# A feed-forward stage made token-major in five steps, with the attention result normalised one stage earlier

## The chip, the cores and the metric

The kernel runs on the 8 cores of one Trainium2 chip, the same program on each. Every core reads all 16 batches and puts its own two first; it computes attention and feed-forward for all 16, because the last stage normalises over all tokens, and writes the result of its two. The metric is the time of the slowest core in microseconds (us). PE is TensorE, DVE VectorE, ACT ScalarE, POOL GpSimd, SP the engine that issues the DMAs.

## The reference

`x` is (16, 256, 128). `_layernorm` has no affine part. Cut to what matters:

```python
mod = silu(c) @ wmod                      # six rows of 128 per batch: sa, ca, ga, sb, cb, gb
h = _layernorm(x) * (1 + ca) + sa
x = x + ga * attn_ref(h, ...)
h = _layernorm(x) * (1 + cb) + sb
x = x + gb * expert_ref(h, ...)

def attn_ref(x, ...):                     # 16 heads of 64, kernelised softmax with 64 features
    attn = num / den[..., None]
    out1 = layernorm(x + attn @ Wo) * ln1_g + ln1_b
    hid = elu(out1 @ W1 + b1)             # 128 -> 512
    return layernorm(out1 + hid @ W2 + b2) * ln2_g + ln2_b
```

`expert_ref` projects `h` to queries, normalises them with the mean and variance over all 4096 tokens, looks up product keys, and mixes 1024 experts. The kernel gets these moments from one 128x129 covariance of `h`, so every batch has to pass through the feed-forward stage before the stage behind it starts.

## The kernel before

Six stages follow one another, each with instruction streams for every engine, and each begins when all engines have left the one before: `setup` (weights transposed and split), `keys_phase` (16 batches), `queries_phase` (32 tiles of 128 tokens), `ffn_phase` (16 batches of two tiles), `fold_phase`, `experts_phase`. Inside a stage `sweep` runs iterations `it`; each step of a batch has a lag, and step `X` works on batch `it - X`. Order on an engine is the order in which the body of its iteration is written. Engines meet in semaphores only.

`queries_phase` ends with the attention result added to `h` (`add_attention`, line 870), its statistics (876, 881) and the reciprocal deviation `rs1` on POOL (937, 939). ACT scales the key sums of a batch into `gs` (line 993) in the even tile in which the batch begins; PE's `make_kv` (1023) needs them in the odd one.

`ffn_phase` works channel-major (features on partitions) but for its three layernorms, which are token-major. The lags are `TURN0, FIRST, HIDDEN, SECOND, GATED, SUM2, TURN2, BACK2, COV = 0..8`. For each batch of two tiles:

- DVE normalises x1 (`normalise_x1`, 1175), PE turns it (1309), ACT applies ln1 twice, full and rounded (1268), POOL makes the low part of the split (1235).
- PE forms the first product in three passes for each of four hidden chunks (86 to 88), ACT adds b1 (1259), DVE takes the minimum with 0 (1205), ACT the exponential (1294), DVE combines to `hid` (1196).
- PE forms the second product, eight instructions for each tile (1319), and adds b2 by a product with ones (1320) and the residual in two parts by products with the identity (1321, 1322).
- DVE takes statistics and moments (1147, 1157), POOL makes the variance with epsilon and its power -1/2 (1226, 1228), DVE normalises to `xn` (1166).
- The normalised y is turned (1309), gated by ACT with one scalar per partition (1279), turned back (1365) and added to x by DVE (1182). The same statistics and normalisation follow, then a turn (1309), the modulation by ACT (1285), a turn back (1380), a copy (1290), and PE adds the batch to the covariance in `pC` (1359).

Beside this, 28 blocks of weights are turned by PE (1386) and copied by DVE (1209), two groups of four blocks in an iteration from iteration 2 on, once all six loads of SP (1411) have landed. POOL makes iotas (1241) in iterations 4 to 11. From iteration `EXPERTS` = 20 on, four rounds of product with `downT` (1395) and gelu (1299) follow, one in an iteration; they use the banks of the first product.

Of the kernel before, what the change touches and what calls it, by code (L numbers as in the profile page):

```python
# [51 lines left out]
LOW = 32  # L52

SA, CA1, GAG, GAB, SB, CB1, GB = range(7)
NV = 8

# [77 lines left out]
def setup(nc, w, io):  # L134
# [5 lines left out]
    with ExitStack() as ctx:  # L140
# [13 lines left out]
        b2 = t.sb("b2", [LOW + 1, D])  # L154
# [19 lines left out]
        highs = ["Wk", "kP0", "kP1", "Wq", "w1", "b2", "qP0", "qP1"]  # L174
# [30 lines left out]
        def _(sp):  # L205
# [3 lines left out]
            sp.wait_ge(made, 2)  # L209
# [9 lines left out]
            for row in (0, LOW):  # L219
                sp.dma_start(b2[row:row + 1, :], io["b2"].rearrange("(a d) -> a d", a=1)).then_inc(loaded_c, 16)  # L220
            for dst, src in (
# [3 lines left out]
                (w["ln1"][:, 1:2], io["ln1_b"].rearrange("(d a) -> d a", a=1)),  # L225
            ):
# [5 lines left out]
            for sem, count in ((loaded_c, 96), (loaded_k, 64), (loaded_w, 48), (loaded_late, 128)):  # L232
                sp.wait_ge(sem, count)

        @block.scalar
        def _(act):
# [12 lines left out]
            act.wait_ge(made, 8)  # L249
            A(w["identR"][:], ident[:], ACT.Copy)  # L250
            A(w["onesR"][:], w["ones"][0:LOW + 1, :], ACT.Copy)
# [11 lines left out]
            act.wait_ge(loaded_c, 96)  # L263
            high("w1", w["w1s"][0][:], w1[:])
            high("b2", w["b2s"][:], b2[:])
# [6 lines left out]
        def _(pool):  # L272
            nc.gpsimd.memset(proj[:], 0.0).then_inc(made, 1)
            nc.gpsimd.memset(b2[:], 0.0).then_inc(made, 1)
# [4 lines left out]
            pool.wait_ge(made, 6)  # L279
# [8 lines left out]
        def _(pe):  # L288
            pe.wait_ge(made, 8)
            for s in steps:  # L290
# [7 lines left out]
                elif s == "mod":  # L298
                    pe.wait_ge(c_ready, 2)
                    pe.wait_ge(loaded_c, 96)  # L300
# [25 lines left out]
        def _(dve):  # L326
# [51 lines left out]
            dve.wait_ge(loaded_c, 96)  # L378
# [3 lines left out]

            low = slice(LOW, LOW + 1)
            wait_high(dve, "b2")
            V.tensor_tensor(w["b2s"][low, :], b2[low, :], w["b2s"][low, :].bitcast(F32), SUB)


def keys_phase(nc, w, h_rows):
# [4 lines left out]
    with ExitStack() as ctx:  # L393
# [27 lines left out]
        stats, var_e, rstd = t.sem("stats"), t.sem("var_e"), t.sem("rstd")  # L421
        agg = t.sem("agg")
        nb_ready, xn_ready, xT_ready, hT_ready, h_scaled, h_ready = (t.sem(n) for n in ("nb_ready", "xn_ready", "xT_ready", "hT_ready", "h_scaled", "h_ready"))
        rows_turned, rows_kept, rows_stored = (t.sem(n) for n in ("rows_turned", "rows_kept", "rows_stored"))
        rows_loaded = [t.sem(f"rows_loaded{i}") for i in range(ROWS_KEPT)]
        kfs_ready = t.sem("kfs_ready")
# [326 lines left out]
def queries_phase(nc, w, ks_rows):  # L753


    with ExitStack() as ctx:
# [53 lines left out]
        def _(dve):  # L810
# [72 lines left out]
            def body(it, par, pair):  # L883
# [13 lines left out]
                if inside(it - 4, TILES):  # L897
                    aggregate(it - 4)
# [47 lines left out]
        def _(act):  # L946
# [29 lines left out]
            def body(it, par, pair):  # L976
# [18 lines left out]
                if par == 1 and inside(pair, BATCH):  # L995
                    keep_kv(pair, 0)
# [1054 lines left out]
```

## Time and profile before

| | us |
|---|---|
| three timed runs | 718.40, 718.79, 736.07 |
| median | 718.79 |
| profiled execution | 719.18 |
| its span on the slowest core (core 2) | 717.1 |
| spans of the eight cores | 711.5 to 717.1 |
| queries stage | from 223.7 to 467.4 |
| feed-forward stage | from 467.8 to 597.9 |

The run of 736.07 belongs to a slower state that this chip shows now and then, and is left out of comparisons. The span runs from the first to the last instruction of a core. The row of a stretch gives the busy time of each engine, the number of instructions, the granted clock of TensorE (1.00 is 2.4 GHz, 0.50 is 1.2 GHz), the share of time that the DMA engines were busy, and what they moved.

### The profile page before, as it was taken

Reading aid. Unit: us, or ns where it says so; the run is one execution under the profiler, and the core shown is the slowest. Engines: PE = TensorE matmul, PEld = TensorE weight load, DVE = VectorE, ACT = ScalarE, POOL = GpSimd, SP = SyncE. Lnnn points to the kernel's source line nnn. Section 1 sums busy time; section 2 is a strip of 40 time slices with the busy share of each in tenths; the row PEclk is TensorE's granted clock in tenths of the full one; section 3 lists DMA queues with packets and bytes.
Section 4 is the critical chain, followed back from the end, with each engine's and each line's share of the span. In section 5 each row is a group of like instructions: output and inputs, shape, how many; then the busy total and the mean of one; then the engine's idle time right before and its main releaser. Section 6 shows DMA issues by size and latency. Waiting matters only on the chain. (4 is left out here: it accounts for less than half of the span.)

```text
span 717.1 us, 12321 instructions; the slowest of 8 cores (711.5 to 717.1 us)
## 1 busy us (share of the span) xinstructions
PE 615.6 (86%) x3816; PEld 486.7 (68%) x3816; DVE 540.4 (75%) x1522; ACT 376.3 (52%) x721; POOL 485.5 (68%) x571
## 2 busy tenths in 40 slices
PE   4689999999997899999999999749999987737566
PEld 4666666666664687788778877649898876315566
DVE  2467888888874788988898889637887755699964
ACT  2446666757644565656565656346777642113320
POOL 2357777677662889999999999613776533267780
PEclk9679999999999999999999999969999999555556
DMA  7400000001001000110110110040000000000000
GB/s 194 109 16 10 15 16 8 16 9 15 7 1 63 31 30 31 60 31 30 30 58 34 31 30 31 0 133 1 1 1 1 1 2 1 1 0 0 5 5 7
DMA packets 15988, 19.15 MB, mean 27 GB/s; under 512 B 2162, under 2 KB 13108, under 8 KB 15796
## 3 DMA queue, kind: packets, MB, share of 16 engines
q1 hardware_dynamic: 15924, 18.37, 9.3%
q8 instruction: 31, 0.51, 0.3%
q14 instruction: 33, 0.27, 0.1%
HBM read 18.02 MB, written 0.34 MB: 26 GB/s over the span
## 5 line engine op out<-in xcount | busy, mean ns | idle before, releaser
L918 POOL TENSOR_TENSOR qry_weigh<-qry_qf,qry_ksb 128x512 f32<-128x512 f32 x64 | 96.8, 1512 | 0.2 <-POOL qry_wsum L922 0.2
L962 ACT ACTIVATE qry_qf<-qry_qf 128x512 f32<-128x512 f32 x64 | 40.2, 629 | 86.6 <-DVE qry_qf L851 86.5
L1062 PEld LDWEIGHTS qry_pO<-w_G,qry_qnT 128*128 128x128 f32 x512 | 62.5, 193 | 6.9 <-ACT qry_qnT L986 4.4
L1062 PE MATMUL qry_pO<-w_G,qry_qnT 128*128 128x128 f32 x512 | 63.3, 277 | 3.5 <-ACT qry_qnT L986 3.5
L580 POOL TENSOR_TENSOR key_half<-key_sq 128x256 f32<-128x256 f32 x64 | 46.7, 730 | 28.4 <-ACT key_sq L705 28.4
L922 POOL TENSOR_TENSOR qry_wsum<-qry_weigh 128x256 f32<-128x256 f32 x64 | 60.6, 947 | 5.0
L641 PE MATMUL key_pG<-key_arg,w_h 128*128 128x512 f32 x128 | 61.8, 606 | 2.3 <-ACT key_arg L711 2.3
L910 POOL TENSOR_TENSOR qry_shift<-qry_sq 128x256 f32<-128x256 f32 x64 | 46.9, 732 | 19.3 <-ACT qry_sq L956 11.6
L458 DVE TENSOR_REDUCE key_rmax<-key_pD 128x1 f32<-128x512 f32 x64 | 44.0, 687 | 20.6 <-PE key_pD L88 20.6
L863 DVE SCALAR_TENSOR_TENSOR qry_qn<-qry_qf,qry_den 128x1024 f32<-128x1024 f32 x32 | 52.0, 1623 | 1.1
L705 ACT ACTIVATE key_sq<-key_pK 128x512 f32<-128x512 f32 x64 | 37.9, 592 | 20.5 <-PE key_pK L88 18.9
L475 DVE TENSOR_TENSOR key_arg<-key_pD,key_diag 128x512 f32<-128x512 f32 x64 | 44.3, 692 | 2.2
L851 DVE TENSOR_TENSOR qry_qf<-qry_pD,qry_off 128x512 f32<-128x512 f32 x64 | 44.3, 692 | 2.2
L592 POOL TENSOR_TENSOR key_kfs<-key_arg 128x512 f32<-128x512 f32 x32 | 40.4, 1283 | 5.2 <-ACT key_arg L711 5.2
L838 DVE TENSOR_REDUCE qry_shift<-qry_pD 128x8 f32<-128x512 f32 x64 | 42.8, 669 | 0.3 <-PE qry_pD L88 0.3
L956 ACT ACTIVATE qry_sq<-qry_pK 128x512 f32<-128x512 f32 x64 | 37.9, 592 | 7.4 <-PE qry_pK L88 6.1
L722 ACT ACTIVATE w_G<-key_pG 128x512 f32<-128x512 f32 x32 | 19.2, 599 | 42.9 <-PE key_pG L641 42.9
L1023 PE MATMUL qry_pS<-w_Wvo,w_G 128*64 128x128 f32 x512 | 35.9, 283 | 6.7 <-ACT w_G L993 6.5
L711 ACT ACTIVATE key_arg<-key_arg,key_ncmax 128x1024 f32<-128x1024 f32 x32 | 36.6, 1146 | 9.2 <-DVE key_ncmax L511 9.1
L1226 POOL TENSOR_SCALAR ffn_ve<-ffn_mv 128x2 f32<-128x2 f32 x32 | 18.3, 573 | 31.8 <-DVE ffn_mv L1157 31.7
L847 DVE TENSOR_REDUCE qry_off<-qry_shift 128x8 f32<-128x264 f32 x64 | 27.0, 422 | 16.4 <-POOL qry_shift L910 14.8
L986 ACT ACTIVATE qry_qnT<-qry_pE 128x512 f32<-128x512 f32 x64 | 34.6, 596 | 6.1 <-PE qry_pE L1047 6.1
(311 smaller groups left out, 1876.2 us busy)
## 6 DMA issues: line engine op xcount, KB each, us to landing
qry_ksb<-ks_rows SPq DMA_DIRECT2D x16, 512.0 KB, 3.8
w_x<-in_L_attn_x SPq DMA_DIRECT2D x4, 512.0 KB, 8.3
key_rows<-h_rows SPq DMA_DIRECT2D x16, 128.0 KB, 3.0
w_wq<-in_L_ffn_w_q SPq DMA_DIRECT2D x1, 1024.0 KB, 9.5
w_G<-in_L_attn_Wk SPq DMA_DIRECT2D x1, 512.0 KB, 3.1
w_G<-in_L_attn_Wq SPq DMA_DIRECT2D x1, 512.0 KB, 6.5
w_G<-in_L_attn_Wv SPq DMA_DIRECT2D x1, 512.0 KB, 7.6
set_wo<-in_L_attn_Wo SPq DMA_DIRECT2D x1, 512.0 KB, 10.3
```

The lines of the kernel that those rows point to most:

```text
L458: nc.vector.tensor_reduce(rmax[:, q, 2 * j + u:2 * j + u + 1], pD[u][:], AX.X, MAX).then_inc(dash_max, 1)
L475: nc.vector.tensor_tensor(arg[:, q, j, u * 512:(u + 1) * 512].rearrange("p (h m) -> p h m", m=M), pD[u][:].rearrange("p (h m) -> p h m", m ...
L580: nc.gpsimd.tensor_tensor(half[:, u, :, :], heads[:, :, 0:DH // 2], heads[:, :, DH // 2:DH], ADD).then_inc(sq_halved, 1)
L592: nc.gpsimd.tensor_tensor(kfs[:, cols], arg[:, q, 0, cols], arg[:, q, 1, cols], ADD).then_inc(kfs_ready, 1)
L641: last = nc.tensor.matmul(pG[u][:], h[:, b, j, :], arg[:, q, j, u * 512:(u + 1) * 512], start=(j == 0), stop=(j == JT - 1))
L838: nc.vector.tensor_reduce(shift[:, u, :, DH // 2], pD[u][:].rearrange("p (h m) -> p h m", m=M), AX.X, MAX).then_inc(dash_max, 1)
L851: nc.vector.tensor_tensor(heads, pD[u][:].rearrange("p (h m) -> p h m", m=M), bc(off[:, u, :], 2, M), SUB).then_inc(arg_ready, 1)
L863: nc.vector.scalar_tensor_tensor(qn[:, n % 2, :].rearrange("p (h m) -> p h m", m=M), qf[:, n % 3, :].rearrange("p (h m) -> p h m", m=M), E ...
L910: nc.gpsimd.tensor_tensor(shift[:, u, :, 0:DH // 2], heads[:, :, 0:DH // 2], heads[:, :, DH // 2:DH], ADD).then_inc(sq_halved, 1)
L918: nc.gpsimd.tensor_tensor(weigh[:, cols], qf[:, n % 3, cols], ksb[:, b % 2, cols], MUL).then_inc(weighed, 1)
L922: nc.gpsimd.tensor_tensor(wsum[:, heads, 0:M // 2], parts[:, :, 0:M // 2], parts[:, :, M // 2:M], ADD).then_inc(w_halved, 1)
L1062: last = nc.tensor.matmul(pO[:, 0, 0:D], qnT[:, p, :], kv[:, b, p, :], start=(p == 0), stop=(p == PAIRS - 1))
```

## The change

- The feed-forward stage works token-major behind the second product. The four rows of a batch that the gating and the modulation need are turned once (four transposes), copied by ACT, stored to HBM by SP and read back per batch with all 128 partitions reading the same row (16 loads, four kept). Gating and modulation then are scalar_tensor_tensor instructions of DVE with such a row as second operand: `(y - mean) * row`, then `* rs + x`. The gate's shift row is added to x by POOL ahead of time (`add_shift`).
- Only the core's own two batches are still turned to channel-major (`turn_x2`).
- The lags become `TURN0, FIRST, SECOND, GATED, MODULATED, COV = 0..5`, and the experts' rounds start in iteration 17 instead of 20.
- The elu is written `max(min(exp(z), 1), z + 1)`: b1 + 1 replaces b1, the minimum moves into the last instruction, and the constant 1 times W2's column sums is taken off together with b2 in the residual's bias `rb`. The residual enters as one f32 product `o1b`, kept by an added ACT instruction.
- The first product is released in two halves (`f1_ready` per two chunks). Three groups of weight blocks are turned in an iteration, and each group waits for its own loads.
- The attention result of batches 0 to 13 is normalised by ACT inside the queries stage, from an offset `nb1` that DVE makes; the other two remain DVE's at the start of the feed-forward stage.
- ACT scales the key sums of the next batch in the odd tile before (`scale_sums`).
- The semaphores of the keys stage are cleared at the start of POOL's queries stream; in setup, b2 becomes one load per partition and its split is dropped.

```diff
-        TURN0, FIRST, HIDDEN, SECOND, GATED, SUM2, TURN2, BACK2, COV = 0, 1, 2, 3, 4, 5, 6, 7, 8
+        TURN0, FIRST, SECOND, GATED, MODULATED, COV = 0, 1, 2, 3, 4, 5
...
-        EXPERTS = BATCH + HIDDEN + 1
+        W_FIRST, W_EACH, W_BANKS = 2, 3, (pC, pXf)
+        EXPERTS = BATCH + FIRST
...
+            def hidden(b):
+                dve.wait_ge(e_ready, b + 1)
+                wait_free(dve, x2_ready, b)
+                V.scalar_tensor_tensor(hid[:, b % 2, :, :], ez[:, b % 2, :, :], 1.0, z[:, b % 2, :, :], MIN, MAX).then_inc(hid_ready, 1)
+            def gated(b):
+                dve.wait_ge(rstd[1], b + 1)
+                dve.wait_ge(xb_ready, b + 1)
+                wait_free(dve, xm_ready, b, per=JT, depth=1)
+                for j in range(JT):
+                    V.scalar_tensor_tensor(yc[:, j, :], pX[b % 2][:, j, :], mv[1][:, b % 2, j, 0:1], rows[:, b % ROWS_KEPT, 0, :],
+                                           SUB, MUL).then_inc(yc_ready, 1)
+                for j in range(JT):
+                    n = b * JT + j
+                    dve.wait_ge(yc_ready, n + 1)
+                    V.scalar_tensor_tensor(w["x"][:, n, :], yc[:, j, :], rs[1][:, b % 2, j:j + 1], w["x"][:, n, :], MUL, ADD).then_inc(xm_ready, 1)
+            def modulate(b):
+                dve.wait_ge(rstd[2], b + 1)
...
             def body(it, par, pair):
...
+                gather(1, it - GATED)
+                aggregate(1, it - GATED)
+                hidden(it - SECOND)
+                modulate(it - MODULATED)
+                normalise_local(it - MODULATED)
+                gated(it - GATED)
+                gather(2, it - GATED)
+                aggregate(2, it - GATED)
...
+            def add_shift(b):
+                pool.wait_ge(rows_loaded[b % ROWS_KEPT], 16 * (b // ROWS_KEPT + 1))
+                x = w["x"][:, b * JT:(b + 1) * JT, :]
+                nc.gpsimd.tensor_tensor(x, x, bc(rows[:, b % ROWS_KEPT, 1, :], 1, JT), ADD).then_inc(xb_ready, 1)
             def body(it, par, pair):
-                rsigma(2, it - SUM2)
...
-                rsigma(1, it - SECOND)
+                add_shift(it - SECOND)
+                rsigma(1, it - GATED)
+                split_o1(it - TURN0)
+                rsigma(2, it - GATED)
...
+                keep_z(it - FIRST)
+                keep_o1(it - TURN0)
+                exponential(it - FIRST)
+                keep_residual(it - TURN0)
...
+            def second(b):
+                wait_free(pe, yc_ready, b, per=JT)
+                pe.wait_ge(o1b_ready, b + 1)
                 for j in range(JT):
+                    tok = slice(j * P, (j + 1) * P)
+                    nc.tensor.matmul(pX[b % 2][:, j, :], o1b[:, b % KEPT, tok], ident[:], start=True, stop=False)
+                    if j == 0:
+                        pe.wait_ge(hid_ready, b + 1)
+                    for f in range(FC):
+                        last = nc.tensor.matmul(pX[b % 2][:, j, :], hid[:, b % 2, f, tok], w["w2"][:, f, :], start=False, stop=(f == FC - 1))
...
             def body(it, par, pair):
...
+                first(it - FIRST)
+                turn_x1(it - TURN0)
+                covariance(it - COV)
+                second(it - SECOND)
+                turn_x2(it - MODULATED)
...
+            for (dst, src), sem in zip(first_loads, loaded_first):
+                sp.dma_start(dst, src).then_inc(sem, 16)
+            sp.wait_ge(rows_kept, 1)
+            sp.dma_start(mod_rows, turned_rows[:].rearrange("b k d -> b (k d)")).then_inc(rows_stored, 16)
...
+            sp.wait_ge(rows_stored, 16)
+            for b in range(BATCH):
+                k = b % ROWS_KEPT
+                if b >= ROWS_KEPT:
+                    sp.wait_ge(h2_ready, (b - ROWS_KEPT + 1) * JT)
+                sp.dma_start(rows[:, k, :, :].rearrange("p k d -> p (k d)"), mod_rows[b:b + 1, :].broadcast_to([P, len(ROWS) * D])).then_inc(rows_loaded[k], 16)
```

In the queries stage:

```diff
+                if par == 1 and inside(pair - 3, EARLY):
+                    mean_offset(pair - 3)
...
-                if par == 0 and inside(pair, BATCH):
-                    nc.scalar.activation(gs[:, pair, :], w["G"][:, pair, :], ACT.Identity, scale=sc[:, pair:pair + 1],
-                                         bias=ehs[:, pair:pair + 1]).then_inc(gs_ready, 1)
+                if it == 0:
+                    scale_sums(0)
+                if par == 1 and inside(pair + 1, BATCH):
+                    scale_sums(pair + 1)
                 if par == 1 and inside(pair, BATCH):
                     keep_kv(pair, 0)
+                if par == 0 and inside(pair - 4, EARLY):
+                    b = pair - 4
+                    act.wait_ge(x1_offset, b + 1)
+                    for n in range(b * JT, (b + 1) * JT):
+                        nc.scalar.activation(x1_of(w, n), x1_of(w, n), ACT.Identity, scale=w["rs1"][:, n:n + 1], bias=w["nb1"][:, n:n + 1])
```

## Rows read from the trace of the kernel before

**Rows 1.** The page, its first line.

```profile
span 717.1 us, 12321 instructions; the slowest of 8 cores (711.5 to 717.1 us)
```

**Rows 2.** Busy us of each engine by stretch: queries, drain of feed-forward; then clock, DMA share, GB/s.

```profile
225.00:455.00 230.00, 213.22 (x1603) 176.55 (x1602) 199.62 (x376) 136.28 (x252) 208.68 (x215) 0.99 0.12 38
...
566.00:598.00 32.00, 27.00 (x212) 24.41 (x211) 15.81 (x60) 16.24 (x29) 9.98 (x17) 1.00 0.01 2
```

**Rows 3.** Timeline of PE's weight loads, one iteration: start us, duration, line, tiles.

```profile
515.58 0.19 PEld L86 LDWEIGHTS ffn_pF<-ffn_o1s,w_w1s_high 128*128 128x128 f32 x1 [0.65 <-POOL ffn_o1s L1235]
...
516.98 0.98 PEld L1319 LDWEIGHTS ffn_pX<-w_w,ffn_hid 128*128 128x128 f32 x8
...
518.08 0.18 PEld L1320 LDWEIGHTS ffn_pX<-w_b2s,w_onesR 33*128 33x128 f32 x1
...
518.58 0.20 PEld L1309 LDWEIGHTS ffn_pA<-w_ident,w_h 128*128 128x128 f32 x2
...
520.53 0.53 PEld L1359 LDWEIGHTS ffn_pC<-ffn_h 128*128 128x128 f32 x4
...
520.98 0.25 PEld L1365 LDWEIGHTS ffn_pY<-w_ident,ffn_yT 128*128 128x128 f32 x2
...
521.71 0.19 PEld L86 LDWEIGHTS ffn_pF<-ffn_o1s,w_w1s_high 128*128 128x128 f32 x1
```

**Rows 4.** Timeline of DVE, the same iteration and the next.

```profile
518.13 0.47 DVE L1147 BATCH_NORM_STATS2 ffn_st<-w_x 128x6 f32<-128x128 f32 x2
518.73 0.25 DVE L1157 BATCH_NORM_AGGREGATE ffn_mv<-ffn_st 128x2 f32<-128x6 f32 x2
518.90 1.19 DVE L1196 SCALAR_TENSOR_TENSOR ffn_hid<-ffn_ez,ffn_z 128x1024 f32<-128x1024 f32 x1
...
523.11 1.52 DVE L1166 TENSOR_SCALAR ffn_xn<-w_x,ffn_mv,ffn_rs 128x128 f32<-128x128 f32 x2
```

**Rows 5.** Timeline of POOL, the same.

```profile
519.07 1.09 POOL L1226 TENSOR_SCALAR ffn_ve<-ffn_mv 128x2 f32<-128x2 f32 x1 [0.65 <-DVE ffn_mv L1157]
...
520.93 0.73 POOL L1235 TENSOR_TENSOR ffn_o1s<-ffn_o1T,ffn_o1s 128x256 fp32r<-128x256 f32 x1
522.46 0.22 POOL L1226 TENSOR_SCALAR ffn_ve<-ffn_mv 128x2 f32<-128x2 f32 x1 [0.79 <-DVE ffn_mv L1157]
522.75 0.74 POOL L1228 TENSOR_TENSOR ffn_rs<-ffn_ve,w_mhalf 128x2 f32<-128x2 f32 x1
523.47 1.08 POOL L1241 IOTA w_iotaE<- 128x1024 f16 x1
```

**Rows 6.** Duration (ns, least, median, most) of DVE's nearest 128x128 instructions.

```profile
L870 DVE TENSOR_TENSOR w_h<-qry_pO,w_h x32: 258/280/292, 252.7 to 465.5; 128x128 f32<-128x128 f32 x32
...
L1166 DVE TENSOR_SCALAR ffn_xn<-w_x,ffn_mv,ffn_rs x32: 334/340/1275, 504.5 to 588.0; 128x128 f32<-128x128 f32 x32
```

**Rows 7.** Timeline of the fill and of the first products that follow.

```profile
468.47 0.20 PEld L1309 LDWEIGHTS ffn_pA<-w_ident,w_h 128*128 128x128 f32 x2 [3.23 <-DVE w_h L1175]
...
482.47 0.43 PEld L1386 LDWEIGHTS ffn_pC<-w_ident,w_krow 128*128 128x128 f32 x4 [3.94 <-DMA w_brow<-in_L_ffn_bn_beta]
...
483.61 0.34 PEld L86 LDWEIGHTS ffn_pF<-ffn_o1s,w_w1s_high 128*128 128x128 f32 x1
...
486.17 1.07 PEld L1319 LDWEIGHTS ffn_pX<-w_w,ffn_hid 128*128 128x128 f32 x8
...
496.51 0.19 PEld L86 LDWEIGHTS ffn_pF<-ffn_o1s,w_w1s_high 128*128 128x128 f32 x1
...
565.23 0.19 PEld L86 LDWEIGHTS ffn_pF<-ffn_o1s,w_w1s_high 128*128 128x128 f32 x1
```

**Rows 8.** Timeline of the drain: the experts' first product, the last gelu.

```profile
584.93 1.87 PEld L1395 LDWEIGHTS ffn_pF<-w_h2T,w_downT 128*128 128x128 f32 x16
...
596.86 1.02 ACT L1299 ACTIVATE w_act_e<-ffn_pF 128x1024 f32<-128x1024 f32 x1 [1.93 <-PE ffn_pF L1395]
```

**Rows 9.** The page's group of PE's key-value products in the queries: busy, mean ns, idle.

```profile
L1023 PE MATMUL qry_pS<-w_Wvo,w_G 128*64 128x128 f32 x512 | 35.9, 283 | 6.7 <-ACT w_G L993 6.5
```

More of the change, by code:

```diff
@@ new lines, in normalise_local @@
+            def normalise_local(b):
+                if not inside(b, LOCAL):
+                    return
+                wait_free(dve, xn_turned, b, depth=1)
+                for j in range(JT):
+                    V.tensor_scalar(xn[:, j, :], w["x"][:, b * JT + j, :], mv[2][:, b % 2, j, 0:1], rs[2][:, b % 2, j:j + 1], SUB, MUL).then_inc(xn_ready, 1)
+            def body(it, par, pair):
+                gather(1, it - GATED)
[6 more added lines that the diff above has]
+                aggregate(2, it - GATED)
@@ new lines, in first @@
+            def first(b):
+                if not inside(b, BATCH):
+                    return
+                pe.wait_ge(o1_split, b + 1)
+                for f in range(FC):
+                    if b and f % 2 == 0:
+                        pe.wait_ge(z_ready, (b - 1) * FC + f + 2)
+                    last = passes(nc, pF[:, f, :], [part[:, f * P:(f + 1) * P] for part in w["w1s"]], [part[:, b % 2, :] for part in o1s])
+                    if f % 2:
+                        last.then_inc(f1_ready, 1)
@@ new lines, in turn_x1, with covariance @@
+            def turn_x1(b):
+                if not inside(b, BATCH):
+                    return
+                if b >= EARLY:
+                    pe.wait_ge(x1_ready, (b - EARLY + 1) * JT)
+                if b:
+                    pe.wait_ge(o1b_ready, b)
+                for j in range(JT):
+                    last = nc.tensor.transpose(pA[:, j * P:(j + 1) * P], x1_of(w, b * JT + j), ident[:])
+                last.then_inc(x1_turned, 1)
+            def covariance(b):
+                if not inside(b, BATCH):
+                    return
+                pe.wait_ge(h2_ready, (b + 1) * JT)
+                if b == 0:
+                    pe.wait_ge(w_kept, NB)
+                cov = pC[:].rearrange("p k d -> p (k d)")[:, 0:D + 1]
+                for j in range(JT):
+                    last = nc.tensor.matmul(cov, h2[:, b % 2, j, 0:D], h2[:, b % 2, j, :], start=(b == 0 and j == 0), stop=(b == BATCH - 1 and j == JT - 1))
+                last.then_inc(cov_ready, 1)
@@ L1396, in body @@
                     last.then_inc(g_ready, 1)
+            for k, col in enumerate(ROWS):
+                last = nc.tensor.transpose(pC[0:BATCH, k, :], mod[:, :, col], ident[:])
+            last.then_inc(rows_turned, 1)
+            for f in range(FC):
+                last = nc.tensor.matmul(pXf[:, 0, 0:1], w["w2"][:, f, :], w["ones"][:, 0:1], start=(f == 0), stop=(f == FC - 1))
+            last.then_inc(w2_summed, 1)
             sweep(pe, BATCH, COV, body)
```

377 lines of the change are left out of this document (163 added, 214 removed).

## The prediction

> **What bounds the kernel now.** I read the page first, then the busy time by stretch, then one iteration of the feed-forward stage engine by engine in the timeline, and last the ends of that stage. The profiled execution took 719.18 us, its slowest core spans 717.1 us [rows 1], and the three timed runs have their median at 718.79. So 2.1 us lie around the span, and I work out changes of the span and subtract them from the median.
>
> The stretches [rows 2] show the stages that the change touches. From 225 to 455 us (queries) POOL is busy for 208.68 of 230 us and PE for 213.22. From 566 to 598, the drain of the feed-forward stage, PE is busy for 27.00 of 32 at clock 1.00; its steady part is read from one iteration.
>
> One steady iteration of the feed-forward stage on PE [rows 3]: the first product starts at 515.58 and again at 521.71, so the period is 6.13 us. Inside it: first product 1.40 (515.58 to 516.98), second product of one tile 1.10 for the four hidden pieces (eight instructions) and 0.50 for b2 and the two residual passes (518.08 to 518.58), twice 3.20 in all, two transposes of x1 0.17 and two of y 0.22 from 518.58 on (0.39), covariance 0.45 (520.53 to 520.98), then three pairs of transposes up to 521.71 (0.73, of which 0.07 is a wait). The sum is 6.06 of 6.13: PE is the bound, everything else waits for it. The reader should see that the drain is longer than needed for another reason: eight steps lie between a batch's first transposition and its covariance.
>
> **The feed-forward stage, PE.** Removed per iteration: the pair of transposes of y forth and the pair back, the pair of xn and the pair of h2 (four pairs at 0.22, 0.88), and per tile the 0.50 for b2 and the residual. Added: per tile one f32 product with the identity, two instructions at the 1.10/8 = 0.14 each of the second product, 0.27. New sum 1.40 + 2 x (1.10 + 0.27) + 0.22 + 0.45 = 4.8 us. That is what PE would allow.
>
> **VectorE.** Removed: normalisation of x1 (2), of x2 and of y (4), the minimum, the sum from PSUM. Added: eight scalar_tensor_tensor of 128x128. No such row exists. The nearest are a tensor_tensor of 128x128, 0.280, and a tensor_scalar of 128x128 with two per-partition operands, 0.340 [rows 6]. I take 0.32, and 0.25 from start to start in a row of them; both ends move an iteration by under 0.2 us. Per iteration: statistics to the start of the hidden combination 0.77 (518.13 to 518.90), the combination 1.19 [rows 4], modulation 1.0, gating 1.0, second statistics 0.85: 4.8 us. Also no more than PE.
>
> **POOL, and what ends last.** Per iteration: adding the shift row (as wide as the split, 0.73), two pairs of variance and power (0.22 and 0.74, 1.0 together with their gaps), the split 0.73 and in eight iterations the iota 1.08 [rows 5]. That is 3.5, or 4.6. No engine is full; the order is what counts. In the new queues POOL runs shift(b-2), rs1(b-3), split(b), rs2(b-3), and DVE runs statistics, hidden, modulate, gated, statistics. So gated waits for rs1, rs1 stands behind the shift, the shift stands behind rs2, and rs2 waits for DVE's last statistics.
>
> Two rows tell how POOL and DVE get in each other's way [rows 4, 5]. The tiny variance instruction takes 0.22 alone and 1.09 where it starts at 519.07 under DVE's hidden combination (518.90 to 520.09): it ends 0.07 after it. The other way round, DVE's normalisation of 0.34 each takes 1.52 for the pair where the iota runs (523.47 to 524.55). Both hidden and the modulation read two SBUF tensors, as do the shift and the split on POOL. Now put H at the end of the hidden combination. rs2 ends 1.1 us after DVE's last statistics, hidden starts 0.7 after them: the shift always asks under the hidden combination and waits. H + 0.65 shift done; + 1.0 rs1 done (1.65); gated's first two (PSUM and one SBUF input) to 2.2; POOL's split holds DVE's last two until 2.4, they end at 3.0; second statistics, next start at 3.83; 0.77 to the next hidden at 4.60; its 1.19 gives 5.8 us. PE's part of that ring (second product 2.6 us after H, then statistics) needs only 4.7. With the iota the shift asks 0.3 to 0.5 after H instead of at H and then shares with the modulation: 6.3 us. Iotas stand in iterations 4 to 11.
>
> The starts of the first product [rows 7] were 496.51 for batch 4 and 565.23 for batch 15: 68.7 us for eleven. New: 7 x 6.3 + 4 x 5.8 = 67.3. Gain 1.4 us only. Bounds: PE's 4.85 each gives 53.4; 7.0 in each iteration with an iota gives 72.2. I take the middle because the hold-up is shown by a row, not supposed.
>
> The Trainium skill, page SBUF — State Buffer, section Who interferes with whom, says that a VectorE instruction with two SBUF inputs holds up a GpSimd instruction that reads SBUF, "not with one that only writes it". By this rule the iota, which reads nothing, runs under the hidden combination and the iteration stays at 6.3; if the rule were wrong it would start at H and the iteration would be 7.0. No row here shows an iota under such an instruction.
>
> **Fill.** Before PE's first transposition come four transposes of the modulation rows and eight instructions for the column sums of W2, twelve in all, at most 2.56/12 = 0.21 each at the slow clock [rows 7] and narrower than those: 1.5 us; DVE's four late normalisations and ACT's copy of the rows lie beside them. Before, PE started at 468.47 on DVE [rows 7], so about 1.1 us is left. Then three groups of weight transposes instead of two stand in iteration 2, and none of them waits for the last load any more (before: 3.94 us until 482.47 [rows 7]). But iteration 2 of POOL starts with the shift of batch 0, whose rows go out and come back through HBM behind the same loads on SP's queue (one store, then 16 loads of 128 x 2 KB, each batch's four ahead of its use): landing 482 to 484 by that row. The split of batch 2 is queued behind it, and PE for that. So batch 2 starts at 485, and batch 4 at 497.9: +1.4, between 0 and +4.
>
> **Drain.** Before, from batch 15's first product (565.23) to the end of the fourth gelu (596.86 + 1.02 = 597.88) [rows 7, 8] 32.65 us; four rounds of product and gelu from 584.93 take 12.95 of it. New: the rounds start in iteration 17 instead of 20. A first product starts 2.7 after a hidden combination's end, so the next one ends 5.8 - 2.7 = 3.1 after that start and batch 15's another 5.6 later (no split any more): 8.7, second product 2.55, four rounds 12.95: 24.2. The covariance of batch 15 (modulated 18.5 after) is ready in time. Gain 8.45; with PE as the bound 10.2.
>
> **Queries and setup.** ACT scales the sums in the odd tile now, where it waits for the arguments of its exponential, and the 28 normalisations fall into the gap that the scaling leaves in the even tile. PE's 6.7 us of waits for the sums [rows 9] vanish. They buy nothing as I see it: POOL is full for 91% and PE's results are taken up later than they are there. Their price if they counted is 6 us. DVE's added offset (128x2) is hidden by its wait for POOL. The clearing of semaphores lies in POOL's idle time at the start. Setup loses a 128-wide instruction at its end, 0.3 us by [rows 6]; b2 is one slow load ahead of x in place of two short ones, and moves x by some half microsecond behind DVE's work.
>
> **Sum.** + 1.4 (fill) - 1.4 (steady) - 8.45 (drain) - 0.3 (setup) = - 8.8. Span 708.3, profiled execution 710.4, median 710.0. Its own range, 705 to 715, comes from the fill (0 to +4) and from 0.3 us either way in eleven iterations.
>
> **Rivals.**
> - PE stays the bound. For it: the sums 4.8 on PE and DVE. Against: the row of 1.09. Steady 53.4 (- 15.3), drain - 10.2, fill + 1.4, setup - 0.3: a median of 694.4. Chance 0.15.
> - The iota is held up too and runs from H on, its 1.08 ahead of the shift's 0.65: 7.0 for those seven, 72.2 instead of 67.3, 715. Chance 0.11.
> - The rows land late, say at 487: 713. Chance 0.04.
> - The queries give PE's waits back: up to 6 us, 704 to 707. Against: POOL's share. Chance 0.08.
> - The other side: PE now has gaps of 1 us in each iteration and the granted clock falls from 2.4 to 1.2 GHz, its lower level. The twelve instructions of the first product took 2.56 us at that level (483.61 to 486.17 [rows 7]) for 1.40, so PE's 4.8 become 8.8. 11 x (8.8 - 6.1) = + 30, and 740. It decides (slower by over 2%, above 733.2) from 8.2 us an iteration. Against: clock 1.00 in the drain with PE at 27 of 32 [rows 2], about the share that I expect. Chance 0.05.
> - The forecast has the rest, 0.57.
>
> Two per cent, about what a measurement of this kernel can tell from no change, is 14.4 us. Faster by more: the first rival and half of the queries', with a little of the forecast's edge: 0.20. Slower by more: the clock, 0.06. Same 0.74. The range leaves out the first rival and the clock: 700 to 717.
>
> **What would show it.** First product of batch 4 near 498, period 5.8 and 6.3 with the iota, shift instructions of 1.3 to 1.6 us on POOL, DVE's gated waiting for rs, hidden to hidden set by them and PE idle for about 1 us before each second product; gelu in iteration 17, stage end near 589; the query stage as long as before. Wrong if the period is near 4.9, if PE waits at the second product for nothing, or if the granted clock in the stage leaves 1.00.

## The result and the profile after

The changed kernel takes 710.01 us (706.73 to 711.13, four runs) against 718.6 us of the kernel before on the same chip: ratio 0.9863, interval 0.9817 to 0.9908. That is within 2%, and 8.6 us less. The 718.6 us are the median of all four runs of the kernel before; without the slow one (736.07) its median is 718.4, and the difference 8.4. The profiled execution took 710.08 us.

The page after, its first line, its TensorE clock in 40 slices, and two of its groups (busy us, mean ns, idle time before them and what ended it):

```profile
span 708.3 us, 12003 instructions; the slowest of 8 cores (702.9 to 708.3 us)
...
PEclk9679999999999999999999999979999997555555
...
L917 POOL TENSOR_TENSOR qry_weigh<-qry_qf,qry_ksb 128x512 f32<-128x512 f32 x64 | 96.5, 1508 | 0.2 <-POOL qry_wsum L921 0.2
...
L1390 PE MATMUL ffn_pX<-w_w,ffn_hid 128*128 128x128 f32 x256 | 36.8, 288 | 13.1 <-DVE ffn_hid L1188 13.1
```

The span went from 717.1 [rows 1] to 708.3 us, as the prediction's sum had it; how much of that is luck is told further down. The last line is new: the second product waits 13.1 us in all for VectorE's hidden combination, where TensorE had no such wait before. The queries' stretch, busy us of each engine as in [rows 2], then a stretch of the drain on the slowest core:

```profile
225.00:455.00 230.00, 216.72 (x1612) 176.26 (x1613) 200.85 (x390) 146.41 (x277) 209.51 (x216) 0.99 0.11 38
...
562.00:587.00 25.00, 17.86 (x134) 16.80 (x132) 16.00 (x59) 8.11 (x10) 9.66 (x16) 0.93 0.02 7
```

Now the steady iteration with an iota, TensorE first (start us, us, line, tiles, idle time before and its releaser). It answers to [rows 3]:

```profile
519.54 0.38 PE L88 MATMUL ffn_pF<-ffn_o1s,w_w1s_high 128*128 128x256 f32 x1 [0.64 <-POOL ffn_o1s L1275]
...
521.72 0.39 PE L1386 MATMUL ffn_pX<-w_ident,ffn_o1b 128*128 128x128 f32 x2
522.78 1.16 PE L1390 MATMUL ffn_pX<-w_w,ffn_hid 128*128 128x128 f32 x8 [0.67 <-DVE ffn_hid L1188]
...
525.68 0.38 PE L88 MATMUL ffn_pF<-ffn_o1s,w_w1s_high 128*128 128x256 f32 x1 [0.63 <-POOL ffn_o1s L1275]
```

The period is 6.14 us, and TensorE now waits twice in it. VectorE and POOL in the same iteration, and in one without an iota (they answer to [rows 4, 5]):

```profile
521.53 1.20 DVE L1188 SCALAR_TENSOR_TENSOR ffn_hid<-ffn_ez,ffn_z 128x1024 f32<-128x1024 f32 x1
522.64 0.60 DVE L1213 SCALAR_TENSOR_TENSOR ffn_hc<-w_x,ffn_mv,ffn_rows 128x128 f32<-128x128 f32 x2
523.17 1.08 DVE L1217 SCALAR_TENSOR_TENSOR ffn_h<-ffn_hc,ffn_rs,ffn_rows 128x128 f32<-128x128 f32 x2
524.97 0.61 DVE L1198 SCALAR_TENSOR_TENSOR ffn_yc<-ffn_pX,ffn_mv,ffn_rows 128x128 f32<-128x128 f32 x2 [0.71 <-POOL ffn_rs L1267]
525.49 0.60 DVE L1203 SCALAR_TENSOR_TENSOR w_x<-ffn_yc,ffn_rs,w_x 128x128 f32<-128x128 f32 x2
...
557.66 1.20 DVE L1188 SCALAR_TENSOR_TENSOR ffn_hid<-ffn_ez,ffn_z 128x1024 f32<-128x1024 f32 x1
...
560.72 0.61 DVE L1198 SCALAR_TENSOR_TENSOR ffn_yc<-ffn_pX,ffn_mv,ffn_rows 128x128 f32<-128x128 f32 x2 [0.34 <-POOL ffn_rs L1267]
...
563.42 1.20 DVE L1188 SCALAR_TENSOR_TENSOR ffn_hid<-ffn_ez,ffn_z 128x1024 f32<-128x1024 f32 x1
```

```profile
521.92 1.05 POOL L1294 IOTA w_iotaE<- 128x1024 f16 x1
522.95 0.89 POOL L1283 TENSOR_TENSOR w_x<-w_x,ffn_rows 128x256 f32<-128x256 f32 x1
523.92 0.22 POOL L1265 TENSOR_SCALAR ffn_ve<-ffn_mv 128x2 f32<-128x2 f32 x1
...
524.91 0.72 POOL L1275 TENSOR_TENSOR ffn_o1s<-ffn_o1T,ffn_o1s 128x256 fp32r<-128x256 f32 x1
...
558.06 1.38 POOL L1283 TENSOR_TENSOR w_x<-w_x,ffn_rows 128x256 f32<-128x256 f32 x1
559.53 0.22 POOL L1265 TENSOR_SCALAR ffn_ve<-ffn_mv 128x2 f32<-128x2 f32 x1
559.83 0.86 POOL L1267 TENSOR_TENSOR ffn_rs<-ffn_ve,w_mhalf 128x2 f32<-128x2 f32 x1
```

The shift asks at 558.06, under `hidden` (557.66 to 558.86), and takes 1.38 us instead of about 0.7; `rsigma` behind it (POOL's pair of variance and power, 559.53 to 560.69) makes VectorE's gated pair wait. The iota runs at its 1.05 us beneath `hidden`.

For the rest I read four lengths on each of the eight cores: the fill (VectorE's first instruction of the feed-forward stage to batch 4's first product), the steady part (to batch 15's first product), the drain (to the end of the last gelu) and what is left. A kernel's steady part agrees between its eight cores to 0.1 us, so these lengths tell more than the runs' times, which also depend on when the slowest core ended its queries.

| kernel | run median, us | fill | steady | drain | last gelu to end | stage begins |
|---|---|---|---|---|---|---|
| before, slowest core | 718.6 | 28.8 | 68.7 | 32.6 | 119.2 | 467.8 |
| after, slowest core | 710.0 | 29.0 | 66.6 | 25.4 | 121.4 | 465.9 |
| before, median of 8 cores | | 25.5 | 68.7 | 34.1 | 119.9 | 465.6 |
| after, median of 8 | | 30.1 | 66.6 | 25.4 | 119.2 | 465.4 |

The slowest cores account for the whole difference: - 1.9 + 0.2 - 2.1 - 7.2 + 2.2 = - 8.8 us.

### The profile page after: what moved, and what is told of

It is laid out like the page before. It is cut to its first block and busy times, and to the rows that moved or that the text cites. A ratio compares the mean times of both kernels' runs of the same rounds, so it can differ in the third digit from the quotient of the medians.

```text
span 708.3 us, 12003 instructions; the slowest of 8 cores (702.9 to 708.3 us)
## 1 busy us (share of the span) xinstructions
PE 596.1 (84%) x3672; PEld 467.1 (66%) x3672; DVE 540.4 (76%) x1547; ACT 375.5 (53%) x717; POOL 489.8 (69%) x586
## 5 line engine op out<-in xcount | busy, mean ns | idle before, releaser
L917 POOL TENSOR_TENSOR qry_weigh<-qry_qf,qry_ksb 128x512 f32<-128x512 f32 x64 | 96.5, 1508 | 0.2 <-POOL qry_wsum L921 0.2
L962 ACT ACTIVATE qry_qf<-qry_qf 128x512 f32<-128x512 f32 x64 | 40.5, 633 | 75.9 <-DVE qry_qf L842 74.8
L1072 PEld LDWEIGHTS qry_pO<-w_G,qry_qnT 128*128 128x128 f32 x512 | 60.2, 191 | 12.1 <-ACT qry_qnT L990 10.2
L1390 PE MATMUL ffn_pX<-w_w,ffn_hid 128*128 128x128 f32 x256 | 36.8, 288 | 13.1 <-DVE ffn_hid L1188 13.1
L1390 PEld LDWEIGHTS ffn_pX<-w_w,ffn_hid 128*128 128x128 f32 x256 | 32.5, 199 | 16.0 <-DVE ffn_hid L1188 16.0
L956 ACT ACTIVATE qry_sq<-qry_pK 128x512 f32<-128x512 f32 x64 | 38.0, 594 | 7.5 <-PE qry_pK L90 7.5
L1317 ACT ACTIVATE ffn_z<-ffn_pF,ffn_b1p 128x256 f32<-128x256 f32 x64 | 25.4, 478 | 30.9 <-PE ffn_pF L90 30.9
```

The costliest lines, as they stand in the source:

```text
L917: nc.gpsimd.tensor_tensor(weigh[:, cols], qf[:, n % 3, cols], ksb[:, b % 2, cols], MUL).then_inc(weighed, 1)
L1072: last = nc.tensor.matmul(pO[:, 0, 0:D], qnT[:, p, :], kv[:, b, p, :], start=(p == 0), stop=(p == PAIRS - 1))
L1390: last = nc.tensor.matmul(pX[b % 2][:, j, :], hid[:, b % 2, f, tok], w["w2"][:, f, :], start=False, stop=(f == FC - 1))
```

## The experiments

Twelve kernels, in three groups that shared their runs of the kernel before (medians 718.88, 719.47 and 718.41 us). The kernel after was not run again beside them, so a difference of under 1 us between two groups' times is not read; the stage lengths are. A table of the same lengths (medians over eight cores) stands behind them.

**1. What sets the steady period: the shift's place, the iotas, TensorE's own work.**

```diff
-                add_shift(it - SECOND)
                 rsigma(1, it - GATED)
                 split_o1(it - TURN0)
+                add_shift(it - SECOND)
                 rsigma(2, it - GATED)
```

> GpSimd's shift add comes after the first rsigma and the split instead of ahead of both. Theory (the ring between VectorE and GpSimd sets the feed-forward period, and the shift, held up under the `hidden` minimum, is its longest link: 1.38 us in a period without an iota, 0.89 us behind an iota): the shift leaves the ring, the first rsigma starts as soon as VectorE's statistics and `hidden` allow, and the period falls from 6.15 us (with an iota) and 5.76 us (without) to 5.2 to 5.4 us in both; in the fill the split of batch 2 no longer stands behind the wait for the rows, worth 1 to 2 us. Together 8 to 12 us: about 699 us. Rival A (TensorE is the bound): its work is not touched, the period stays 6.15 and 5.76 us, 710 us. Rival B (the hold-up only moves: the shift now runs under the gated or modulate pairs of VectorE and lengthens those): the period falls by less than 0.3 us, 706 to 710 us.

Measured: 705.64 us, ratio to before 0.9808 (0.9788 to 0.9828). The period went to 5.34 us without an iota and 5.82 with one, between the theory and the rival B, and the steady part from 66.6 to 63.4. The fill did not move. The 699 us expected were missed by 6.6. So the hold-up of the shift was in the ring, but part of it only moved.

The iotas behind the last rsigma of the stage (`for` loop after the sweep), alone and together with the edit above:

> The ten iotas leave the feed-forward iterations and stand behind GpSimd's last rsigma of the stage, where it has nothing else to do. Theory: an iota is in the ring only by what GpSimd is late for the shift; the eight periods of 6.15 us become 5.76 us (the period measured without an iota), 8 x 0.39 = 3.1 us, 707 us. Rival (the ring is not the bound, or GpSimd's spare time covers an iota): unchanged, 710 us. If the iotas at the end held up VectorE or the experts stage, it would be slower than 711 us.

> Both edits: shift add behind rsigma and split, iotas behind the stage's last rsigma. Theory: with the shift out of the ring the iota has 1 us or more of slack, so little is added to the edit of the shift alone: period 5.2 to 5.3 us, 698 us, within 1.5 us of the shift edit alone. Rival (both edits add up because GpSimd's own work per period is the bound): 3 us or more below the shift edit alone, 696 us or less.

Measured: 709.79 (0.9876, 0.9859 to 0.9892) and 704.90 us (0.9802, 0.9782 to 0.9822). By the times both seem to be worth nothing beside their partners. The 707 and 698 us expected were both missed. The stages say otherwise: steady 64.6 and 60.4 us, periods 5.77 and 5.34 from batch 6 on (the two before took 6.26 and 6.43, and 6.28 and 6.01). That is 2.0 us less than with the iotas inside, where 3.1 were expected. The gain was given back after the last gelu, 124.7 and 123.7 us instead of 119.2. POOL's timeline of the kernel with both, on core 1, shows where, at the stage's end:

```profile
569.62 8.09 POOL L1294 IOTA w_iotaE<- 128x1024 f16 x8
...
578.21 0.29 POOL L1297 IOTA w_order<- 128x160 f32 x1
582.32 2.36 POOL L1541 TENSOR_TENSOR w_upg<-w_up,fold_gate_row 128x1024 f32<-128x1024 f32 x1 [3.82 <-ACT fold_gate_row L1558]
```

The last gelu ended at 576.0 on this core and POOL at 578.5; only then did the fold begin, and its first work on POOL, which waits for the others, came at 582.32. From the gelu's end to that first work it took 6.31 us, where the cores of the kernel after took 2.85 to 3.67. So POOL accounts for some 3 of the 4.5 us. The rest goes with the granted clock, 0.72 in the 20 us behind the last gelu, against 0.77 or 0.78 on the cores of the kernel after that took 119.2. VectorE of the same kernel, one full period:

```profile
549.74 1.20 DVE L1188 SCALAR_TENSOR_TENSOR ffn_hid<-ffn_ez,ffn_z 128x1024 f32<-128x1024 f32 x1
550.85 0.61 DVE L1213 SCALAR_TENSOR_TENSOR ffn_hc<-w_x,ffn_mv,ffn_rows 128x128 f32<-128x128 f32 x2
551.38 0.61 DVE L1217 SCALAR_TENSOR_TENSOR ffn_h<-ffn_hc,ffn_rs,ffn_rows 128x128 f32<-128x128 f32 x2
551.90 0.60 DVE L1198 SCALAR_TENSOR_TENSOR ffn_yc<-ffn_pX,ffn_mv,ffn_rows 128x128 f32<-128x128 f32 x2
552.42 1.08 DVE L1203 SCALAR_TENSOR_TENSOR w_x<-ffn_yc,ffn_rs,w_x 128x128 f32<-128x128 f32 x2
553.54 0.49 DVE L1164 BATCH_NORM_STATS2 ffn_st<-w_x 128x6 f32<-128x128 f32 x2
...
555.08 1.20 DVE L1188 SCALAR_TENSOR_TENSOR ffn_hid<-ffn_ez,ffn_z 128x1024 f32<-128x1024 f32 x1
```

No wait is left on VectorE in this period (none of its rows, the left-out ones included, shows one), and its second gated pair takes 1.08 us where it took 0.60: the shift runs beside it now.

TensorE with eight more transposes in each of nine iterations:

```diff
                 second(it - SECOND)
+                if 7 <= it < BATCH:
+                    for q in range(8):
+                        nc.tensor.transpose(pB[:, 256:256 + P], w["w2"][:, q % FC, :], ident[:])
                 turn_x2(it - MODULATED)
```

> The kernel after with eight more 128x128 transposes of TensorE (about 0.9 us at the full clock, results unused) in nine of the feed-forward iterations, between the second product and the turn. Theory (TensorE, with 4.4 us of work in 5.8 to 6.15, is not what sets the period): the extra work goes into its idle time, 710 to 711 us. Rival (TensorE is the bound): nine times 0.9 us more, 718 us.

Measured: 709.57 us (0.9874, 0.9858 to 0.9891). The steady part is 0.4 us longer for 7 us of added work; the timeline of TensorE shows the added group where its wait for the split had been:

```profile
522.93 1.06 PE L1390 MATMUL ffn_pX<-w_w,ffn_hid 128*128 128x128 f32 x8
523.83 1.04 PE L1435 MATMUL ffn_pB<-w_ident,w_w 128*128 128x128 f32 x8
524.63 0.38 PE L88 MATMUL ffn_pF<-ffn_o1s,w_w1s_high 128*128 128x256 f32 x1
```

TensorE is not the bound of the kernel after. The first rival of the prediction is out.

**2. Where the gain can be kept, and the drain.** The ten iotas go into POOL's waits of the fill (two pieces ahead of the first split, three and the 128x512 one behind it, three and the 128x160 one behind the second), once with the late shift, once without. The third kernel also holds the shift back:

```diff
                 pool.wait_ge(rows_loaded[b % ROWS_KEPT], 16 * (b // ROWS_KEPT + 1))
+                if b:
+                    pool.wait_ge(xm_ready, b * JT)
```

> Shift add behind rsigma and split, and the iotas in GpSimd's waits of the fill: two pieces ahead of the first split, three pieces and the 128x512 one behind the first split, three pieces and the 128x160 one behind the second. The runs with the iotas behind the stage's last rsigma ended the stage's GpSimd work late (578.5 us, its first work of the fold at 582.3) and gave 4.4 us of the gain back after the last gelu. Theory (that give-back came from the stage not ending before GpSimd does): feed-forward stage 113 us from its first TensorE instruction to the last gelu, and 119 to 121 us from there to the end, as in the kernel after, so 697 us. Rival (the rest of the program takes 124 us because of the lower clock that a faster stage meets): 704 to 705 us, as with the iotas at the end.

> The kernel after, its shift add where it was, with only the iotas moved into the fill. Theory: eight periods of 6.15 us become 5.77 us (3 us less) and nothing is given back at the stage's end, so 707 us, where the same with the iotas at the end measured 709.8. Rival (iotas ahead of the splits delay the first products): 710 us or more.

> The same, and the shift add of a batch also waits until VectorE has done the second gated pair of the batch before. In the run with the iotas at the end VectorE had no idle time left in a period of 5.34 us, and its second gated pair took 1.08 us, where it takes 0.60 us without the shift beside it. Theory (VectorE's own work and this hold-up are now the bound): the pair takes 0.60 us, the period falls to 4.86 us in eleven iterations, 5 us less than without the wait, about 692 us. Rival A (the shift then delays the second rsigma, and its wait takes the place of the hold-up): within 1 us of the kernel without the wait. Rival B (TensorE with 4.4 us of work and its wait for hidden becomes the bound): period 5.1 us or more, a gain of 2.5 us at most.

Measured: 702.86 us (0.9777, 0.9746 to 0.9808), 708.34 (0.9840, 0.9812 to 0.9867) and **695.01** (0.9679, 0.9660 to 0.9698). Most of the give-back after the last gelu is gone (120.5 and 120.3 us), so most of it was POOL's late end. The first missed its 697 us in all four runs (700.53 to 704.45). In the profiled one seven cores span 694.0 to 699.0, and the slowest 702.5 with a fill of 32.3 where the others had 29.5 to 30.9. The trace shows what held that core: its granted clock was 0.50 from 465 to 481 us. The twelve instructions ahead of TensorE's first transposition took it 2.37 us (1.25 on core 1), and the second product of batch 0 3.69 (2.43 on core 1). Each other core had at most one of the two. Holding the shift back took 0.47 us off each period from batch 6 on, 5.34 to 4.87 (theory 4.86), and 4.8 us off the steady part. The time fell by 7.9 us; by the medians the other part lies in fill and drain, and the 692 us expected were missed by 3. VectorE and POOL of that kernel:

```profile
526.92 0.60 DVE L1198 SCALAR_TENSOR_TENSOR ffn_yc<-ffn_pX,ffn_mv,ffn_rows 128x128 f32<-128x128 f32 x2
527.44 0.60 DVE L1203 SCALAR_TENSOR_TENSOR w_x<-ffn_yc,ffn_rs,w_x 128x128 f32<-128x128 f32 x2
528.08 0.49 DVE L1164 BATCH_NORM_STATS2 ffn_st<-w_x 128x6 f32<-128x128 f32 x2
```

```profile
526.79 0.80 POOL L1275 TENSOR_TENSOR ffn_o1s<-ffn_o1T,ffn_o1s 128x256 fp32r<-128x256 f32 x1
528.19 0.75 POOL L1285 TENSOR_TENSOR w_x<-w_x,ffn_rows 128x256 f32<-128x256 f32 x1 [0.59 <-DVE w_x L1203]
529.03 0.22 POOL L1265 TENSOR_SCALAR ffn_ve<-ffn_mv 128x2 f32<-128x2 f32 x1
```

A wait of 0.59 us on POOL, where it has time, takes 0.48 us off VectorE, which has none. The shift now runs under statistics, which read one tensor.

The gelu steps three iterations later (`EXPERTS = BATCH + FIRST + 3`, and the sweeps of TensorE and ScalarE three longer):

> The kernel after with the gelu steps of the experts' first product three iterations later (behind the last covariance instead of behind the last second product). Theory (the drain got shorter because these steps of 3.23 us each begin three iterations earlier against the stage's last work): the four steps begin at the end of the last covariance, 582.9 us in the profile, instead of 573.8, and the stage ends 9 us later, 719 us. Rival (the drain is bounded by VectorE's last modulate and the covariance, which end at 583): no more than 2 us later, 712 us.

Measured: 718.20 us (0.9989, 0.9973 to 1.0005), drain 34.4 instead of 25.4. The four steps keep their distance of 3.23 us and start late:

```profile
585.59 1.02 ACT L1358 ACTIVATE w_act_e<-ffn_pF 128x1024 f32<-128x1024 f32 x1 [18.58 <-PE ffn_pF L1456]
588.82 1.02 ACT L1358 ACTIVATE w_act_e<-ffn_pF 128x1024 f32<-128x1024 f32 x1 [2.20 <-PE ffn_pF L1456]
```

So undoing only the early start of these steps takes back 8.2 of the change's 8.6 us.

**3. The queries and the fill.** The scaled key sums back in the even tile of the kernel after, and moved in the kernel before:

```diff
-                if it == 0:
-                    scale_sums(0)
-                if par == 1 and inside(pair + 1, BATCH):
-                    scale_sums(pair + 1)
+                if par == 0 and inside(pair, BATCH):
+                    nc.scalar.activation(gs[:, pair, :], w["G"][:, pair, :], ...)
```

> The kernel after with the key sums scaled again in the pair's own even tile by ScalarE, as before. Theory (TensorE's 6.7 us of waits for the scaled sums were made good elsewhere in the queries, whose GpSimd was 91% busy): the time stays at 710 us within 1 us, with TensorE's waits for these sums back in the list. Rival (the move bought the queries stage 1 us or more): 711 to 713 us or more.

> The kernel before with one edit of the change alone: key sums scaled in the preceding tile. Theory: 719 us within 1 us, TensorE's waits of 6.7 us for these sums gone from the list. Rival: 713 to 717 us.

Measured: 717.10 us (0.9982, 0.9967 to 0.9998) and 716.51 (0.9978, 0.9965 to 0.9991). The theory misses both, the first by 7 us, and both rivals hold. TensorE's waits for these sums came back in the first (5.3 us from 240 to 440) and were gone from the list of the second. In the kernel before the move is worth 1.9 us; in the kernel after it is worth 7. ScalarE, then POOL, in the kernel after with the sums in the even tile (L962 is the exponential, L956 the square, L917 the weighing of the key rows):

```profile
329.89 1.23 ACT L997 ACTIVATE w_G<-w_G,w_hsum,w_cmax 128x1024 f32<-128x1024 f32 x1
331.03 0.87 ACT L1005 ACTIVATE w_h<-w_h,w_nb,w_rs 128x128 f32<-128x128 f32 x2
331.80 0.62 ACT L962 ACTIVATE qry_qf<-qry_qf 128x512 f32<-128x512 f32 x1
332.32 0.58 ACT L956 ACTIVATE qry_sq<-qry_pK 128x512 f32<-128x512 f32 x1
...
344.81 1.23 ACT L997 ACTIVATE w_G<-w_G,w_hsum,w_cmax 128x1024 f32<-128x1024 f32 x1
```

```profile
332.98 1.51 POOL L909 TENSOR_TENSOR qry_shift<-qry_sq 128x256 f32<-128x256 f32 x1 [0.79 <-ACT qry_sq L956]
334.45 1.27 POOL L917 TENSOR_TENSOR qry_weigh<-qry_qf,qry_ksb 128x512 f32<-128x512 f32 x1
```

With 1.23 and 0.87 us ahead of the exponential the next square is late, and POOL, which is the full engine of this stage, waits 0.79 us for it. POOL's addition behind the wait then takes 1.51 us, where it takes 0.74 at this place in the kernel after, and the weighing 1.27 instead of 2.25. The three together are + 0.6 us. A pair of tiles takes 14.92 us instead of 14.32, but only from the fifth pair on, where the normalisations begin; the first four last 14.4 or less. Twelve pairs by 0.59 us are 7.1, the difference of the times. The stage behind begins at 471.9 instead of about 464. So ScalarE's normalisation costs the queries some 7 us where the sums stand beside it, and the move of the sums hides it.

The order of the fill, alone on the kernel after and on the 695.0 us version:

```diff
-                first(it - FIRST)
-                turn_x1(it - TURN0)
+                for step, b in ((first, it - FIRST), (turn_x1, it - TURN0))[::-1 if it in (1, 2) else 1]:
+                    step(b)
```

> The kernel after with the order of iterations 1 and 2 as the kernel before had it in one of them: TensorE turns the next batch's rows ahead of the first product, and ScalarE keeps them ahead of the first product's result. From the stage's begin to batch 4's first product the kernel before took 25.5 us on five cores and 27.5 to 29.7 on three; the kernel after takes 28.9 to 30.1. Theory (the fill grew because each batch's turn, split and first product follow one another, 5.6 us a batch at the lower clock): the fill gets 2 to 3 us shorter, 707 us. Rival (the fill is set by the rows' landing, for which GpSimd waited 4.8 us, and by the weight turns): less than 1 us, 710 us.

> The fastest version so far (shift add behind rsigma and split and held until VectorE's second gated pair is done, iotas in the fill: 695.0 us) with the fill order of iterations 1 and 2 as in the run beside it. Theory: 2 to 3 us less, 692 us. Rival: 695 us. GpSimd's iotas in the fill could now delay the splits, which would show as 696 us or more.

Measured: 708.19 us (0.9869, 0.9847 to 0.9891) and 695.42 (0.9691, 0.9670 to 0.9713). The fill stays at 30.0 and goes to 29.4 us, and the 707 and 692 us of the theories were missed: nothing gained. TensorE's timeline of the first shows that the wait was exchanged; the turn is early, but it waits for ScalarE's residual of the batch before:

```profile
471.45 0.69 PE L1402 MATMUL ffn_pA<-w_ident,w_h 128*128 128x128 f32 x2 [2.56 <-ACT ffn_o1b L1343]
```

Medians over the eight cores, us:

| kernel | fill | steady | drain | last gelu to end | stage begins |
|---|---|---|---|---|---|
| after | 30.1 | 66.6 | 25.4 | 119.2 | 465.4 |
| shift late | 30.3 | 63.4 | 24.6 | 119.3 | 464.3 |
| iotas last | 30.0 | 64.6 | 23.8 | 124.7 | 463.2 |
| shift late, iotas last | 30.8 | 60.4 | 23.0 | 123.7 | 463.0 |
| more work on TensorE | 30.1 | 67.0 | 25.1 | 119.3 | 463.1 |
| shift late, iotas in the fill | 30.3 | 60.4 | 23.8 | 120.5 | 463.2 |
| iotas in the fill | 28.8 | 64.6 | 23.8 | 120.3 | 463.8 |
| shift late and held, iotas in the fill | 28.7 | 55.6 | 22.5 | 121.3 | 463.2 |
| gelu late | 29.5 | 66.6 | 34.4 | 120.3 | 464.8 |
| sums in the even tile | 29.2 | 66.6 | 25.4 | 120.4 | 471.9 |
| before, sums moved | 26.3 | 68.7 | 32.6 | 119.6 | 463.3 |
| early turn | 30.0 | 66.6 | 24.6 | 119.2 | 462.6 |
| all | 29.4 | 55.6 | 22.5 | 120.9 | 463.4 |

## Why the prediction came out, step by step

- **The sum** was - 8.8 us of span, 710.0 us; measured - 8.8 and 710.0. That the two agree to 0.1 us is luck. Against the prediction the slowest core came out 1.2 us shorter in the fill, 0.7 in the steady part and 1.6 ahead of the stage (setup and queries), and 1.2 longer in the drain and 2.2 behind the last gelu.
- **The ring of VectorE and POOL** bounds the steady part, as said. Periods predicted 5.8 and 6.3 us, measured 5.76 and 6.15; eleven intervals 67.3, measured 66.6. The count was off by one: eight of the eleven have an iota in them, not seven, and three have none. Moving the shift and moving the iotas shortened the period, and adding work to TensorE did not lengthen it, as that mechanism demands. One link was mis-told: "POOL's split holds DVE's last two until 2.4". The split (524.91 to 525.63) and the last pair (525.49, 0.60 us) overlap for 0.14 us only, and the pair keeps its 0.60. The loss lies earlier, in the rsigma behind the shift, done 1.8 us after the end of `hidden` instead of 1.65.
- **The price of the 128x128 instruction**, unknown then and taken at 0.32, with 0.25 from start to start: 0.335 to 0.352, and 0.60 for a pair, 0.26 from start to start. VectorE's 4.8 us an iteration stand confirmed by the version with the held shift: VectorE without a wait, 4.87.
- **The iota** runs beneath `hidden` at 1.05 us, from 521.92 on, in the rows above. The Trainium skill, SBUF — State Buffer, section Who interferes with whom, has it that a VectorE instruction with two SBUF inputs does not hold up a GpSimd instruction which only writes SBUF; the trace agrees. The second rival (7.0 us) is out.
- **Drain:** predicted 24.2, measured 25.4. The mechanism is right, as the late gelu shows (34.4). The term mis-sized is the work after the last first product: on the slowest core, granted 0.93 of the clock in this stretch, the second product of batch 15 took 3.33 us (570.45 to 573.78) where the sum had 2.55. Two cores had clock 1.00 throughout and a drain of 23.8, near the 24.2.
- **Fill:** predicted batch 4 at 497.9, or 30.1 us behind VectorE's first instruction; measured 29.0 on the slowest core, 30.1 in the median. The size was near, and the step failed. POOL did wait for the rows, 4.8 us, and the split of batch 2 stood behind it; they landed at 479.8 instead of 482 to 484. But the link behind it, "The split of batch 2 is queued behind it, and PE for that", did not hold. TensorE and POOL of the slowest core:

```profile
478.63 1.15 PE L1390 MATMUL ffn_pX<-w_w,ffn_hid 128*128 128x128 f32 x8
...
482.21 0.63 PE L1445 MATMUL ffn_pC<-w_ident,w_down 128*128 128x128 f32 x4 [0.44 <-DVE w_keysT L1239]
482.60 0.36 PE L88 MATMUL ffn_pF<-ffn_o1s,w_w1s_high 128*128 128x256 f32 x1
```

```profile
479.78 0.73 POOL L1283 TENSOR_TENSOR w_x<-w_x,ffn_rows 128x256 f32<-128x256 f32 x1 [4.78 <-DMA ffn_rows<-mod_rows]
480.46 0.73 POOL L1275 TENSOR_TENSOR ffn_o1s<-ffn_o1T,ffn_o1s 128x256 fp32r<-128x256 f32 x1
```

The split ended at 481.19, and batch 2's first product started at 482.60 without a wait; on six other cores the split ended 0.7 to 2.1 us ahead as well, and only on one did TensorE wait for it, 0.50 us. Until then TensorE did its own queue: the second product of batch 0, which the shorter lags put ahead of batch 2's first product, and three groups of weights, the third with a wait of 0.44 us for VectorE's copy out of the bank that it needs. That is why taking the split from behind the rows' wait did not shorten the fill.
- **Fill, what was lost:** "+ 1.4" holds only against the core that I read: five of eight cores of the kernel before filled in 25.5 us, and the slowest had waited 3.94 us for a load [rows 7]. Against the median core the fill lost 4.6 us. The slowest core against those five: the first product of batch 0 starts 0.4 us later behind VectorE's first instruction, the step from there to batch 1 takes 5.6 instead of 4.7 us, to batch 2 7.5 instead of 6.0, to batch 3 6.8 instead of 5.6, to batch 4 5.5 instead of 6.1. On the five cores with 30.1 the clock adds the rest: the twelve instructions ahead of the first transposition (three cores) or the second product of batch 0 (two cores) ran at the lower granted clock, for 1.1 to 1.4 us more. This is read from the traces; no run took the second product or the third group of weights out of iteration 2.
- **Queries:** predicted nothing; the stage behind them begins 1.9 us earlier on the slowest core, 0.2 in the median of the profiled execution, and between 0.8 and 3.0 in the medians of the ten other kernels that keep the change's queries. The size was near, and the step behind it failed. That the normalisations "fall into the gap that the scaling leaves" is true; that the waits of 6.7 us "buy nothing" is not. The scaling moved alone saves 1.9 us, and beside the normalisations 7. POOL's 91% was read as room for all others. The experiment shows that what makes ScalarE's square late makes POOL late: 0.79 us of wait in a pair, 0.59 us on the pair.
- **Setup** - 0.3: the keys began at 29.23 instead of 29.57 us, as said.
- **After the last gelu** nothing was predicted. The slowest core took 121.4 instead of 119.2 us, with clock 0.70 against 0.78 in the first 20 us; one other core took 121.4 too, with the same 0.70, and six 119.1 to 119.3. Why one falls lower is open.
- **The clock** as a rival did not come in the steady part: the granted clock from 495 to 562 us is 1.00, the level of 2.4 GHz, with TensorE busy for 54.10 of 67 us.

## What to carry to other kernels

When no engine is full, list each queue's order and look for the instruction that stands ahead of the one the full ring needs: here a 0.7 us addition with no hurry was ahead of a 1 us chain that everything waited for, and one line moved, with one wait added, took the steady part from 64.6 to 55.6 us once the iotas were out of it. A wait that a trace shows is not yet the wait that counts: POOL's 4.8 us for the rows stood ahead of the split that TensorE needs, and TensorE was still busy when the split was done. A wait put on an engine with slack can be a gain on the one without. Compare stage lengths on all cores before you call an edit worthless: moving the iotas gained 2.0 us of steady time alone and 3.0 beside the late shift, and showed as 0.2 and 0.7 in the time, because an engine had work left at the end of the stage. And a term read on the slowest core alone may be that core's accident.

## What the runs showed of the hardware

- VectorE's scalar_tensor_tensor on 128x128 f32 with one scalar per partition: 0.34 us alone, 0.26 from start to start; a pair beside POOL's 128x256 addition 1.08 instead of 0.60 where both its tensors lie in SBUF. The pair that reads PSUM and SBUF kept 0.60 under the split.
- Under VectorE's 1.2 us combination of two SBUF tensors POOL's addition took 1.38 instead of 0.73 and its tiny instruction 0.77 instead of 0.22, the iota an unchanged 1.05.
- Fill and drain come in lengths some 1.5 us apart from core to core and kernel to kernel, most often near 28.7 or 30.1 and 23.8 or 25.4 us. In the kernel after the three shorter fills (28.9 to 29.3) go with a granted clock of 0.63 between 466 and 480 us, the five longer (30.1) with 0.51 to 0.55; the two drains of 23.8 go with 1.00 from 562 to 587, the longer with 0.91 to 0.93.
